# Eight factors of the token sums move to a ring of their own, copied by ScalarE

## The edit

The eight numbers of v that the token sums read come from a new tile `vel`, three deep, that ScalarE fills one step behind its copies of the transposes. `tokens` waits for that copy. GpSimd may overwrite its slot when the transposes of three steps ago are through, where it waited for that step's token sums before; it still copies the same 40 columns.

```diff
+        vel = sb("vel", [P, RING, C], F32, s1)
...
+        s_vel = sem("s_vel")
...
-                after(pool, s_acc, (t - RING + 1) * C if not isinstance(t, int) or t >= RING else 0)
+                after(pool, s_ta, t - RING + 1 if not isinstance(t, int) or t >= RING else 0)
...
+            def velocity(j, t):
+                if isinstance(t, int) and t in (0, FIRST):
+                    act.wait_ge(s_pre, N_PRE // 2 if t < FIRST else N_PRE)
+
+                after(act, s_acc, (t - RING + 1) * C if not isinstance(t, int) or t >= RING else 0)
+                nc.scalar.activation(vel[:, j, :], steps[:, t, K_V:K_V + C], ACT.Copy).then_inc(s_vel, 1)
...
             for t in range(1, 3):
                 high_parts(t % RING, t)
+                velocity(t - 1, t - 1)
             act.wait_ge(s_rawlo, N_LO[3])
             split_chunk(0)
             with act.Fori(0, CHUNKS - 1) as n:
                 i = n + 1
                 for j in range(RING):
                     high_parts(j, i * RING + j)
+                    velocity((j - 1) % RING, i * RING + j - 1)
                 split_chunk(i)
             with act.Fori(0, T // RING - CHUNKS) as n:
                 i = n + CHUNKS
                 for j in range(RING):
                     high_parts(j, i * RING + j)
+                    velocity((j - 1) % RING, i * RING + j - 1)
+            velocity((T - 1) % RING, T - 1)
...
             def tokens(i, j, t, u):
 
                 after(dve, s_hst[j], 16 * i)
+                dve.wait_ge(s_vel, t + 1)
...
-                        slot[:, j, O_V + l:O_V + l + 1], prev, ALU.mult, ALU.add).then_inc(s_acc, 1)
+                        vel[:, j, l:l + 1], prev, ALU.mult, ALU.add).then_inc(s_acc, 1)
```

## The program it belongs to

```python
def step(levels, v):
    e = [v]
    for k in range(1, d):                      # d = 4
        e.append(_outer(e[-1], v) / (k + 1))
    new = []
    for k in range(d):
        acc = levels[k] + e[k]
        for i in range(k):
            acc = acc + _outer(levels[i], e[k - 1 - i])
        new.append(acc)
    sig = jnp.concatenate(new, axis=-1)
    return (tuple(new), sig)
_, sigs = jax.lax.scan(step, init, dx)
sigs = jnp.transpose(sigs, (1, 0, 2))
h = sigs @ W.T + b
...
h = h + attention(layernorm(h))
h = h + experts(layernorm(h))
```

## Where the time went without the edit

| what | value |
|---|---|
| time, median of 3 runs | 1691.86 us (1691.37 to 1692.79) |
| the profiled execution: time / span | 1690.72 / 1688.9 us |
| granted TensorE clock, mean | 0.999 of full speed |
| last slot copy of the signature stage | starts at 450.4 us |
| busy from 100 to 400 us: TensorE, VectorE, ScalarE, GpSimd | 299.3, 250.2, 46.0, 190.4 us |
| GpSimd waits for h_sb (VectorE) ahead of its slot copy | 96.1 us, 44 times |
| GpSimd waits for w_hi (ScalarE) ahead of w_lo | 51.7 us, 16 times |
| ScalarE waits for the transposes | 366.5 us, 61 times |
| starts of the copy at_hi in four steps in a row | 293.89, 300.91, 307.94, 315.25 us |

### Profiler output for the unedited kernel

How to read it: one execution, slowest core, us unless ns; L and a number is a source line. 1 busy time by engine, 2 the same in 40 slices (tenths; PEclk the granted TensorE clock), 3 DMA queues, 4 the chain that set the end, 5 groups by cost and what they waited for, 6 DMA issues and landing times.

```text
span 1688.9 us, 30688 instructions
## 1 busy us (share of the span) xinstructions
PE 1661.4 (98%) x7957; PEld 1372.1 (81%) x7957; DVE 1292.6 (77%) x2997; ACT 831.8 (49%) x1477; POOL 989.5 (59%) x1126
## 2 busy tenths in 40 slices
PE   6999999999999999999999999999999999999998
PEld 4888888888878888888888888888888888888886
DVE  8888888888757777777777777777777777777765
ACT  2111111111136666666656666666656666665664
POOL 5666666665515555565565556566566556556565
PEclk9999999999999999999999999999999999999999
DMA  3111011100014655555565645565565565556563
GB/s 99 30 29 29 28 29 29 29 19 9 16 43 107 133 125 127 139 124 124 127 136 118 137 118 126 122 148 116 124 127 127 125 139 124 122 130 133 114 139 81
DMA packets 170270, 164.70 MB, mean 98 GB/s; under 512 B 77604, under 2 KB 106012, under 8 KB 170240
## 3 DMA queue, kind: packets, MB, share of 16 engines
q1 hardware_dynamic: 170240, 164.35, 42.7%
HBM read 149.82 MB, written 14.45 MB: 97 GB/s over the span
## 4 chain that ended last, share of the span: by engine, by line
PE 90%; DMA 3%; issue 2%; DVE 2%; POOL 2%; SPq 1%; ACT 0%; POOLq 0%; DVEq 0%; ACTq 0%
PE x_ps L1199 7%; PE u_ps L1052 7%; PE u_ps L1054 7%; PE u_ps L1053 7%; PE x_ps L1209 7%; PE x_ps L1200 7%; PE x_ps L1205 6%; PE x_ps L1213 6%; PE x_ps L1206 6%; PE y_ps L1241 6%; PE y_ps L1238 6%; PE y_ps L1239 6%; PE u_ps L1074 3%; DMA cbb<-routing_weights 3%; PE ta_ps L1061 2%
## 5 line engine op out<-in xcount | busy, mean ns | idle before, releaser
L542 POOL TENSOR_TENSOR scaled<-sig,cbb 128x512 f32<-128x512 f32 (+1 forms) x512 | 648.5, 1274 | 479.0 <-ACT sig L684 427.9
L989 DVE TENSOR_TENSOR x_ps<-x_ps,scaled 128x512 f32<-128x512 f32 (+1 forms) x512 | 351.2, 689 | 257.5 <-POOL scaled L542 254.0
L690 ACT ACTIVATE hid_hi<-x_ps 128x512 fp32r<-128x512 f32 (+1 forms) x544 | 322.2, 592 | 247.6 <-DVE x_ps L989 234.7
L684 ACT ACTIVATE sig<-x_ps 128x512 f32<-128x512 f32 (+1 forms) x544 | 321.8, 592 | 173.1 <-PE x_ps L1209 114.4
L995 DVE TENSOR_TENSOR hid_lo<-x_ps,hid_hi 128x512 fp32r<-128x512 f32 (+1 forms) x544 | 365.8, 672 | 26.8 <-ACT hid_hi L690 25.1
L1199 PE MATMUL x_ps<-x_hi,w_hi 128*128 128x512 f32 (+1 forms) x544 | 226.4, 416 | 0.6 <-ACT sig L684 0.5
L588 ACT ACTIVATE at_hi<-ta_ps 128x512 fp32r<-128x512 f32 x63 | 37.7, 598 | 374.0 <-PE t_ps L1063 374.0
L1241 PE MATMUL y_ps<-hid_lo,w_hi 128*128 128x512 f32 (+1 forms) x544 | 210.9, 388 | 0.3 <-DVE hid_lo L995 0.3
L1205 PE MATMUL x_ps<-x_hi,w_hi 128*128 128x512 f32 (+1 forms) x544 | 210.9, 388 | 0.1
L1209 PE MATMUL x_ps<-x_lo,w_hi 128*128 128x512 f32 (+1 forms) x544 | 210.7, 387 | 0.0
L1200 PE MATMUL x_ps<-x_hi,w_lo 128*128 128x512 f32 (+1 forms) x544 | 210.6, 387 | 0.0
(11 more groups left out here) (148 smaller groups left out, 2416.5 us busy)
## 6 DMA issues: line engine op xcount, KB each, us to landing
cbb<-routing_weights SPq DMA_DIRECT2D x240, 512.0 KB, 6.1
chunk<-ffw SPq DMA_DIRECT2D x16, 408.0 KB, 3.3
cbb<-routing_weights SPq DMA_DIRECT2D x14, 384.0 KB, 5.0
h_tokens<-h_sb SPq DMA_DIRECT2D x63, 64.0 KB, 1.5
h_attended<-h SPq DMA_DIRECT2D x32, 126.0 KB
h2c<-h_attended SPq DMA_DIRECT2D x60, 64.0 KB, 2.2
out<-y_sb SPq DMA_DIRECT2D x60, 64.0 KB, 3.7
h_tok<-h_tokens SPq DMA_DIRECT2D x30, 126.0 KB
```

Source lines behind the costliest of these rows:

```text
L542: nc.gpsimd.tensor_tensor(scaled[:, j, 0:w], sig[:, j, 0:w], cbb[:, k % 2, (q - 2) % BATCH, 0:w], ALU.mult).then_inc(s_sc, 1)
L684: nc.scalar.activation(sig[:, SIG_SLOT[q], 0:width(g)], x1_ps[:, q % 2, 0:width(g)], ACT.Silu).then_inc(s_silu, 1)
L690: nc.scalar.activation(hid_hi[:, k, 0:width(g)], x3_ps[:, X3_SLOT[q], 0:width(g)], ACT.Copy).then_inc(s_hi, 1)
L989: nc.vector.tensor_tensor(hid, hid, factor, ALU.mult).then_inc(s_h, 1)
```

## Measured

Change in run time: +0.57%.

The changed kernel takes 1701.77 us (median of 6 runs, 1701.53 to 1702.07) against 1692.03 us (6 runs, 1691.37 to 1692.79) of the kernel before: ratio 1.0057, 95% interval 1.0046 to 1.0068. It is 9.7 us slower. The profiled execution took 1701.57 us, its span is 1699.7 us.

What follows compares the result with a forecast made beforehand. The prediction took TensorE to bound the signature stage at 7.03 us a step, with the earlier release gaining nothing; 1691.9 us plus 2.0 us for the added copy made 1693.9 us, range 1691.5 to 1696.3.

Steps and rivals of the forecast that it cites:

- TensorE sets the pace and the freed slot gives it nothing: Signature stage: TensorE is 99.8% busy at 7.03 us a step, so removing GpSimd's 96.1 us of waiting gains nothing.
- Every third step hangs on ScalarE's chunk copy, GpSimd's subtraction, the slot and VectorE's sum: Steps with a weight chunk: this chain delays TensorE's transposes, 7.31 us instead of 7.03, and the added copy lies in it.
- Its size: ScalarE's added 8-column copy between at_xy and w_hi: 0.06 to 0.25 us, likeliest 0.13, about 2.0 us over 15 chunk steps.
- VectorE's added wait: Once a step in the signature stage, VectorE waits for a copy made some 5 us earlier; costs next to nothing.
- The sum: Whole kernel: 1691.9 us plus 2.0 us for the added copy in about 15 chunk steps gives 1693.9 us.
- The strongest other way: Chunk steps: less VectorE and GpSimd overlap returns 0.28 us in each of 15, 1687.7 us; faster by over 0.2% given 0.05.

## Review

### Why the prediction was wrong

The main cause of the measured outcome is the place of the new tile, not its work. vel takes 96 bytes of each partition ahead of the tiles at_hi, at_lo and at_xy, which TensorE loads as weights in the 28 products of each step; the tiles it streams against them, ws_hi, ws_lo and ws_xy, lie ahead of vel and stay. The distance between at_hi and ws_hi, 81920 bytes before (320 x 256), became 82016, no multiple of 256 any more. A product then takes 0.234 us from start to start instead of 0.227, and a step without a weight chunk 7.21 us instead of 7.03, with TensorE busy and its granted clock at 1.00 in both. The kernel before with 96 unused bytes in the same place, and nothing else changed, took 1700.4 us against 1692.3 us, 8.1 us more; the changed kernel lost 9.7 us. With vel followed by 160 unused bytes, so that the distance is a multiple of 256 again, the changed kernel took 1693.9 us. That the partner of at_hi is ws_hi, and not another unmoved tile ahead of vel, is argued from what the products read; no run moved the ws tiles alone.

Point by point:

- *TensorE sets the pace and the freed slot gives it nothing.* Right. With the distance mended (the 160 unused bytes), ordinary steps, those without a weight chunk, of the changed kernel take 7.03 us, neither less nor more than before, though GpSimd's 96.1 us of waiting for the token sums are gone. They came back as waits for ScalarE's rounded chunk (51.7 us before, 119.4 us after) and for VectorE's sum (27.8 us).
- *Every third step hangs on ScalarE's chunk copy, GpSimd's subtraction, the slot and VectorE's sum, and ScalarE's new copy lies in that chain.* Right. The chunk copy starts 0.37 us behind its predecessor instead of 0.26, and the step takes 7.40 us instead of 7.30, both with the tiles where the change puts them and with the distance mended.
- *Its size, estimated at 0.06 to 0.25 us and taken as 0.13 us, 2.0 us in 15 steps.* Near. Measured are 0.10 to 0.11 us a step, 15 x 0.105 = 1.6 us. With the distance mended the changed kernel is 1.8 us over the kernel before by the medians (ratio 1.0008, 0.9999 to 1.0018, so not clear of noise by itself), and 1.76 us over it from the fourth to the last of the 63 steps in the traces.
- *VectorE's added wait costs next to nothing.* Right, by the same 7.03 us of the ordinary step.
- *The sum: 1691.9 us plus the copy, and no more.* This step failed. It carried TensorE's 7.03 us a step over unchanged, and listed as added only what is executed: a copy and VectorE's wait. The allocation of vel is in the diff too, ahead of the operands of the engine that sets the pace, and the sum had no term for it. That term is 8.1 us by the kernel with unused bytes alone, four times the one that was counted, and it put the time 5.5 us above the upper end of the range.
- *The strongest other way, that less overlap of VectorE and GpSimd gives back the 0.28 us lost in each step with a weight chunk, 1687.7 us.* It did not occur: from the start of the chunk's copy (w_hi) to that of VectorE's sum (a_sb) it was 4.74 us before and 4.72 us after, and with the distance mended the step is 0.10 us longer, not shorter.

The Trainium skill, in "TensorE: Matmul & The Clock Gate", under "Step-by-step: what each phase is for", gives TensorE two independent read ports into SBUF, one for the streamed operand and one for the weight load, and says that loading the next tile's weights takes no read bandwidth from the running matmul. Taken by itself that leads one to expect that it doesn't matter where the two operands lie to each other. Here it does: 7.16 us a step with at_hi, at_lo and at_xy alone moved by 128 bytes, 7.05 us with all tiles of the stage moved by 128 bytes together. The measurement decides for this kernel's float32r products; whether the port, the memory behind it or something else is what the two meet in, no run shows.

The Trainium skill, in "SBUF — State Buffer", under "Operand start alignment", asks of an operand's start only a multiple of its element size and calls that a matter of legality, not speed. All kernels here keep to that, as every tile ahead of another holds whole float32 numbers, and their steps still differ by up to 0.18 us in 7.03.

### What to carry to other kernels

A new tile, however small, moves every tile allocated behind it. Where TensorE sets the pace, compare the starts of its operands before and after, and if they changed against each other, first time the old kernel with the same number of unused bytes: that splits a loss into place and work in one run: here 8.1 us for the place. A share of busy time cannot show such a loss; the distance between the starts of the same instruction in both traces can.

### What the runs showed of the hardware

- In this kernel the pace of a 512-column float32r product went with the distance between the starts of its stationary and its moving tile. At 81920 and 82176 bytes, multiples of 256, it was 0.227 to 0.228 us; 64, 96 and 128 bytes over such a multiple it was slower, 0.232 to 0.234 us, with steps of 7.19, 7.21 and 7.16 us instead of 7.03. The place of at_hi as such did not count: with at_hi 128 bytes further on in both, the step took 7.05 us where ws_hi had moved by 128 bytes too and 7.16 us where it had not. A multiple of 512 isn't needed: 82176 bytes is 321 x 256, and the kernel took 1692.1 us. Other distances weren't tried.
- The place of the tiles that VectorE and GpSimd work on made no difference that could be measured: with at_hi 128 bytes on, the kernel took 1697.8 us with s2r to a_sb 96 bytes on, and 1698.1 us with them in place (ratios 1.0033 and 1.0035).
- ScalarE started its next copy 0.10 us behind one of 8 columns, although that is shown as 0.21 us long; behind 256 columns it was 0.26 us, shown as 0.38 us. Here an instruction's length overstates what it delays.
- Open: in the profiled execution of the changed kernel TensorE's granted clock falls to 0.50, the lower of its two levels (1.2 GHz), from about 30.3 to 33.9 us, after 2.0 us without work ahead of the transposes at 29.15 us. The kernel before had 1.8 us without work there and no fall; with 256 unused bytes it had 2.0 us and no fall either, so that idle time alone doesn't tell the two apart. The fall made that step 8.82 us long instead of 7.13. The same fall is in the profiled executions of the kernel before with all tiles moved together, which took no longer in the median than the kernel before, and of three others; so it isn't tied to the added work. The six executions of the changed kernel had mean granted clocks of 0.997 to 1.000, and the times don't follow them (1701.53 us at 1.000, 1701.57 us at 0.998, 1702.07 us at 0.999). The place and the copy already make 8.1 + 1.8 = 9.9 us where 9.7 us were lost, and what the fall adds to the median was not settled.
